# Four graph blocks on one core: the second attention with one block for each target tile

## The chip, the cores and the metric

The kernel runs on one core of a Trainium2 chip. The metric is the device time of one execution in microseconds (us); lower is better. The engines work in parallel, each through its own list of instructions in order, and wait for one another through semaphores: TensorE (PE) multiplies matrices into PSUM, ScalarE (ACT) applies functions, VectorE (DVE) does elementwise work and reductions, GpSimd (POOL) does elementwise work too, and SyncE (SP) issues transfers from memory.

## The reference, cut to what matters

A graph of 256 nodes with 768 features and 4352 edges goes through four blocks, each with a layer norm and a relu ahead of it and a residual add behind it. Blocks 0 and 1 are five layers of relation-wise graph convolution with two gates; they take the first 716 us. Blocks 2 and 3 each hold two graph attention layers. The second attention layer of block 2 is the one the change touches (one head, 256 features):

```python
def gat_conv(x, src, dst, W, a_src, a_dst, bias, heads):
    h = (x @ W).reshape(n, heads, -1)
    alpha_s = (h * a_src[None]).sum(-1)
    alpha_d = (h * a_dst[None]).sum(-1)
    e = jax.nn.leaky_relu(alpha_s[src] + alpha_d[dst], NEG_SLOPE)
    m = jax.ops.segment_max(e, dst, num_segments=n)
    e = jnp.exp(e - m[dst])
    denom = jax.ops.segment_sum(e, dst, num_segments=n)
    alpha = e / (denom[dst] + 1e-16)
    out = jax.ops.segment_sum(h[src] * alpha[:, :, None], dst, num_segments=n)
    return out.reshape(n, -1) + bias
h = jax.nn.relu(gat_conv(h, src, dst, W1, a_src1, a_dst1, b1, 4))
h = jax.nn.relu(gat_conv(h, src, dst, W2, a_src2, a_dst2, b2, 1))
h = jax.nn.relu(h @ Wm1 + bm1)
return h @ Wm2 + bm2
```

## The kernel before, in words

The 256 nodes are two tiles of 128 (t = 0, 1). With so few nodes an attention layer is dense: for every target tile and head a matrix of 128 targets by 256 sources holds a logit for each pair. `noedge_d` is -1e30 where a pair has no edge, and `cnt` counts how many edges a pair has. Every engine's program is written out by hand in one order; nothing plans or reorders it, and each helper first waits on a semaphore. A layer g (the change touches g = 1) takes these steps:

- `masks` (PE, L1620) puts the no-edge matrix into PSUM, `logit_rows` (PE, L1582) and `rows_hi`, `rows_lo` (ACT L675, DVE L2190) make the target and source terms of the logits, and `projection` (PE, L1591) makes h.
- `logits` (PE, L1630 and L1632 for one head) adds both terms to the mask in PSUM: the source term as one matmul over both target tiles (512 columns), the target term as one matmul of 256 columns for each tile.
- `leaky` (ACT, L935) takes the logits from PSUM to the buffer `attn` (`zb`) through the leaky relu, `negated_max` (DVE, L2215) takes the maximum of every target row, and `exponential` (ACT, L942) takes exp of each tile, 256 columns an instruction.
- `turn_weights` (PE, L1652) transposes `attn` in pieces of 128 x 128, `counted` (DVE, L2231) multiplies them by the counts on the way back to `attn`, and `weighted` (PE, L1668) multiplies them with h (and a column of ones, for the denominators), target tile d = 0 and then d = 1.
- `one_head_out` (DVE, L2254, L2255, L2262) divides and adds the bias, tile by tile, and `transpose_tile` (PE, L1547) turns the result for the two-layer perceptron behind it (L1718, L1726).

Which (tile, head) pairs go through such a step together is set by a table, and so are the PSUM banks that a block of them uses:

```python
BLOCKS = [[[(t, h) for h in range(4)] for t in range(NT)], [[(t, 0) for t in range(NT)]],
LOGIT_BANKS = [(0, 4), (0,), (4, 6, 4, 6), (4,)]
TURN_BANKS = [(6, 0), (1,), (0, 4, 6, 0), (5,)]
```

The second layer has a single block of both tiles, so that `leaky`, `negated_max` and `counted` are one instruction of 512 columns each. The copies of h from PSUM (`keep_h`, ACT L675 to `h_aug`) stand between them on ACT, and the second tile's `projection` stands between `logits` and `turn_weights` on PE. The last attention layer (g = 3) has the same form and stays as it is.

Of the kernel before, what the change touches and what calls it, by code (L numbers as in the profile page):

```python
# [16 lines left out]
P = 128  # L17
N = 256
NT = N // P
# [53 lines left out]
def kind_of(i, s):  # L73
    if s + 3 in FOLD_AT[i]:
# [32 lines left out]

BLOCKS = [[[(t, h) for h in range(4)] for t in range(NT)], [[(t, 0) for t in range(NT)]],
          [[(t, h0 + h) for h in range(4)] for t in range(NT) for h0 in (0, 4)], [[(t, 0) for t in range(NT)]]]
PBASE = [sum(len(p) for p in BLOCKS[:g]) for g in range(len(GAT))]  # L110
EBASE = [sum(len(b) for p in BLOCKS[:g] for b in p) for g in range(len(GAT))]
IN_CHUNKS = [6, 2, 6, 6]
LOGIT_BANKS = [(0, 4), (0,), (4, 6, 4, 6), (4,)]
TURN_BANKS = [(6, 0), (1,), (0, 4, 6, 0), (5,)]
SUM_BANKS = [(2, 4), (2, 4), (2, 4), (0, 6)]
# [16 lines left out]
def build(nc, x, ei, qT, consts, brows, gbias, gavec, W, out):  # L132
    ctx = ExitStack()
    with ctx:
# [48 lines left out]
        identb = sb("ident_b", [P, P], BF16)  # L183
# [249 lines left out]
        def logit_piece(g, u):  # L433

            n, b0 = len(BLOCKS[g][u]), LOGIT_BANKS[g][u]
            return ps[:, b0:b0 + n // 2, :], zb[:, u * 1024:u * 1024 + n * N].rearrange("p (b n) -> p b n", n=512)

        def turned_piece(g, u):

            n, b0 = len(BLOCKS[g][u]), TURN_BANKS[g][u]  # L440
            return ps[:, b0:b0 + n // 2, :]

# [230 lines left out]
        def _(act):  # L673
# [316 lines left out]
            rows_hi(1, 1)  # L990
            leaky(1, 0)
            keep_h(1, 0)
            exponential(1, 0)
            keep_h(1, 1)
# [55 lines left out]
        def _(pe):  # L1050
# [561 lines left out]
            def masks(g, u):  # L1612

                p = BLOCKS[g][u]
                b0 = LOGIT_BANKS[g][u]
                for b in range(len(p) // 2):
                    t = p[2 * b][0]
                    both = noedge_d[:, g // 2, :, :] if len(BLOCKS[g]) == 1 else \
                        noedge_d[:, g // 2, t, :].unsqueeze(1).broadcast_to([P, 2, N])
                    pe.matmul(ps[:, b0 + b, :].rearrange("p (h n) -> p h n", h=2), identb[:], both, start=True, stop=False)  # L1620

            def logits(g, u):

                p, b0 = BLOCKS[g][u], LOGIT_BANKS[g][u]
                pe.wait_ge(g_rows_lo, 2 * g + 2)
                for b in range(len(p) // 2):
                    both = ps[:, b0 + b, :].rearrange("p (h n) -> p h n", h=2)
# [67 lines left out]

            transpose_tile(0, gout, gout_ready, 0, 2, 3)
            masks(1, 0)
            logit_rows(1, 0)
            transpose_tile(1, gout, gout_ready, 0, 2, 7)
            projection(1, 0, 0, 1)  # L1700
            logit_rows(1, 1)
            projection(1, 0, 1, 2)
            logits(1, 0)
            projection(1, 1, 0, 2)
            turn_weights(1, 0)
            pe.wait_ge(g_h_copied, 4)
            pe.wait_ge(g_weights_ready, PBASE[1] + 1)
            for d in range(NT):
                weighted(1, d, 0, 1, SUM_BANKS[1][d], True)

# [99 lines left out]
        def _(dve):  # L1810
# [407 lines left out]
            def counted(g, u):  # L2218
# [4 lines left out]
                if len(BLOCKS[g]) == 1:  # L2223
                    c3 = cnt[:, g // 2, :, :]
                    w, e3 = (v.rearrange("p (s n) -> p s n", s=NT) for v in (w, turned_piece(g, u)[:, 0, :]))
                else:
                    t = p[0][0]
                    c3 = cnt[:, g // 2, :, t * P:(t + 1) * P].unsqueeze(2).broadcast_to([P, NT, 4, P])
                    w = w.rearrange("p (s h n) -> p s h n", s=NT, n=P)
                    e3 = turned_piece(g, u).rearrange("p s (h n) -> p s h n", n=P)  # L2230
                TT(w, e3, c3, ALU.mult).then_inc(g_weights_ready, 1)  # L2231
# [50 lines left out]
            rows_lo(1, 1)  # L2282
            negated_max(1, 0)
            counted(1, 0)
            for d in range(NT):
# [158 lines left out]
```

## Time and profile before

| what | before |
|---|---|
| median of three runs | 818.01 us |
| the three runs | 817.75, 818.01, 819.62 us |
| the profiled execution's own time | 819.71 us |
| its span (first to last instruction) | 817.8 us |
| TensorE busy | 774.5 us, 95% of the span |
| VectorE busy | 604.0 us, 74% |
| ScalarE busy | 424.5 us, 52% |
| GpSimd busy | 517.3 us, 63% |
| mean granted TensorE clock | 0.996 of full speed |

A busy share is a mean over the whole span, and says little about one stage. The second attention is 9 us of the 818, and there the engines take turns. For such a stage the chain of waits is the view to read: it goes from step to step along whatever the next step waited for, and the time at which one named instruction starts tells how long the stage was.

### The profile page before, as it was taken

The numbers are of one execution on the slowest core, as the hardware profiler recorded it, in microseconds if no ns is written. First come the engines' busy times: TensorE is split into PE (matmuls) and PEld (weight loads), VectorE is DVE, ScalarE is ACT, GpSimd is POOL, SyncE is SP. The second block draws the span as 40 slices with busy tenths as digits, with TensorE's granted clock in tenths as the row PEclk, the third lists the DMA queues.
The fourth block names the chain that finished last, engine by engine and source line by source line (L and its number), as shares of the span: only waits on it lengthen the run. The fifth ranks groups of instructions, "written<-read, shape, count | busy, mean of one in ns | idle before, by whom it ended". The sixth has DMA issues, their size and how long they took to land.

```text
span 817.8 us, 10580 instructions
## 1 busy us (share of the span) xinstructions
PE 774.5 (95%) x4192; PEld 643.2 (79%) x4196; DVE 604.0 (74%) x662; ACT 424.5 (52%) x507; POOL 517.3 (63%) x221
## 2 busy tenths in 40 slices
PE   7999999999988999998898989999999999998998
PEld 4669986776646699776666658999999999975897
DVE  8966249999999640789999987764696498565454
ACT  6424446777764342677676825434443453253741
POOL 0625619999998184699999955770785177805500
PEclk9999999999999999999999999999999999999999
DMA  9036526445332364270153328556356445350001
GB/s 367 30 80 234 162 73 178 91 138 155 115 116 78 118 232 152 56 200 4 65 193 116 115 79 292 175 194 227 117 161 213 167 153 203 109 232 0 2 1 39
DMA packets 24409, 111.01 MB, mean 136 GB/s; under 512 B 3620, under 2 KB 6180, under 8 KB 23976
## 3 DMA queue, kind: packets, MB, share of 16 engines
q1 hardware_dynamic: 23240, 104.24, 39.5%
q10 hardware_dynamic: 1120, 6.10, 1.9%
q8 instruction: 33, 0.54, 0.3%
q14 instruction: 16, 0.13, 0.0%
HBM read 100.63 MB, written 0.79 MB: 124 GB/s over the span
## 4 chain that ended last, share of the span: by engine, by line
PE 62%; POOL 16%; DVE 16%; ACT 3%; issue 2%; DMA 0%; DVEq 0%; ACTq 0%
PE ps L1094 27%; POOL prod L591 10%; DVE prod L1981 9%; PE ps L1060 8%; PE ps L1125 5%; PE ps L1607 3%; DVE qi_t L1999 3%; PE ps L1385 2%; POOL prod L594 2%; PE ps L1252 2%; PE ps L1273 2%; PE ps L1432 2%; POOL w_lo L579 2%; PE ps L1668 1%; ACT prod L808 1%
## 5 line engine op out<-in xcount | busy, mean ns | idle before, releaser
L579 POOL TENSOR_TENSOR w_lo<-w_raw,w_hi 128x1536 fp32r<-128x1536 f32 x49 | 183.3, 3752 | 142.8 <-ACT w_hi L675 142.6
L591 POOL TENSOR_TENSOR prod<-prod 128x1024 f32<-128x1024 f32 x94 | 222.7, 2391 | 27.1 <-DVE prod L1981 27.0
L808 ACT ACTIVATE prod<-ps 128x1024 f32<-128x1024 f32 x192 | 187.2, 1023 | 72.1 <-PE ps L1385 59.5
L1981 DVE TENSOR_TENSOR prod<-prod,ps 128x2048 f32<-128x2048 f32 x96 | 217.7, 2280 | 6.7 <-ACT prod L808 4.5
L675 ACT ACTIVATE w_hi<-w_raw 128x1536 fp32r<-128x1536 f32 x60 | 88.9, 1487 | 119.1 <-PE ps L1094 108.3
L1385 PE MATMUL ps<-sel_pair,h_and_q 128*128 128x512 f32 x384 | 129.2, 449 | 16.6 <-ACT prod L808 16.3
L1094 PE MATMUL ps<-w_hi,yt_hi 128*128 128x384 f32 x480 | 122.9, 336 | 0.1
L1094 PE MATMUL ps<-w_lo,yt_hi 128*128 128x384 f32 x480 | 121.9, 334 | 0.0
L1094 PE MATMUL ps<-w_hi,yt_lo 128*128 128x384 f32 x480 | 121.9, 334 | 0.0
L1385 PEld LDWEIGHTS ps<-sel_pair,h_and_q 128*128 128x128 f32 x384 | 67.2, 191 | 52.2 <-ACT prod L808 31.6
L1060 PE MATMUL ps<-w_raw,h_t 128*128 128x384 f32 x312 | 106.5, 486 | 0.0
L1094 PEld LDWEIGHTS ps<-w_lo,yt_hi 128*128 128x128 f32 x480 | 86.8, 188 | 0.0
L1094 PEld LDWEIGHTS ps<-w_hi,yt_lo 128*128 128x128 f32 x480 | 86.7, 188 | 0.0
L1094 PEld LDWEIGHTS ps<-w_hi,yt_hi 128*128 128x128 f32 x480 | 85.4, 188 | 0.8 <-POOL w_lo L579 0.8
L1060 PEld LDWEIGHTS ps<-w_raw,h_t 128*128 128x128 f32 x312 | 59.0, 190 | 34.2
L1869 DVE TENSOR_TENSOR ps<-ps,rinv 128x512 f32<-128x512 f32 x54 | 36.7, 694 | 55.5 <-PE ps L1125 54.9
L1432 PEld LDWEIGHTS ps<-prod,ident 128*128 128x128 f32 x464 | 57.6, 198 | 12.9 <-DVE qi_t L1999 6.3
L1432 PE MATMUL ps<-prod,ident 128*128 128x128 f32 x464 | 59.8, 284 | 6.8 <-POOL prod L591 6.7
L594 POOL TENSOR_TENSOR prod<-prod 128x512 f32<-128x512 f32 x45 | 58.3, 1295 | 3.5
L1999 DVE TENSOR_REDUCE qi_t<-prod 128x32 f32<-128x512 f32 (+1 forms) x67 | 58.9, 884 | 1.2 <-POOL prod L594 1.2
L675 ACT ACTIVATE yt_hi<-ps 128x512 fp32r<-128x512 f32 (+1 forms) x58 | 35.0, 611 | 40.9 <-DVE ps L1869 40.6
L1856 DVE TENSOR_TENSOR w_lo<-w_raw,w_hi 128x1536 fp32r<-128x1536 f32 x11 | 20.0, 1819 | 44.5 <-ACT w_hi L675 44.5
(254 smaller groups left out, 1103.8 us busy)
## 6 DMA issues: line engine op xcount, KB each, us to landing
w_raw<-weights SPq DMA_DIRECT2D x105, 768.0 KB, 4.4
wa_in<-weights SPq DMA_DIRECT2D x6, 768.0 KB, 5.9
w_gat<-weights SPq DMA_DIRECT2D x6, 768.0 KB, 8.0
w_query<-weights SPq DMA_DIRECT2D x3, 768.0 KB, 11.7
h_and_q<-stage_hi SPq DMA_DIRECT2D x24, 96.0 KB, 2.1
h_and_q<-stage_lo SPq DMA_DIRECT2D x24, 96.0 KB, 2.2
a_vec<-gat_vectors ACTq DMA_DIRECT2D x1, 2048.0 KB, 9.6
q_t<-queries ACTq DMA_DIRECT2D x1, 1536.0 KB, 11.5
```

The costliest lines, as they stand in the source:

```text
L579: pool.tensor_tensor(Wl[:, j, :], raw_slab(U, 0, j), Wh[:, j, :], ALU.subtract).then_inc(w_lo_by_pool, 1)
L591: pool.tensor_tensor(v[:, :, 0:32], v[:, :, 0:32], v[:, :, 32:64], ALU.add).then_inc(folded_once, 1)
L594: pool.tensor_tensor(v[:, :, 0:16], v[:, :, 0:16], v[:, :, 16:32], ALU.add).then_inc(folded_twice, 1)
L675: return act.activation(o, i, ACT.Copy)
L808: act.activation(slot_view(s)[:, :, 32 * u:32 * u + 32], args.rearrange("p b (n l) -> p (b n) l", l=LH), ACT.Sigmoid).then_inc(sigmoid_rea ...
L1060: return pe.matmul(ps[:, bank + h, 0:FH], left, raw_slab(U, c, k // 2)[:, o:o + FH], start=start, stop=stop)
L1094: mm = pe.matmul(ps[:, bank + h, 0:FH], Y[:, s, k, t * P:(t + 1) * P], Wx[:, j, c0:c0 + FH], start=False, stop=(last and k == KC - 1 and n ...
L1125: ins = pe.matmul(ps[:, 4 + j, kk * N:(kk + 1) * N], Hx[:, t, k * P:(k + 1) * P], A[:, t, v - 1, :], start=(n == 0), stop=(n == 3))
L1385: mm = pe.matmul(ps[:, bank + h, :], HQ[:, b, u, f * P:(f + 1) * P], SEL[:, h * 512:(h + 1) * 512], start=True, stop=True)
L1432: mm = pe.matmul(o, ident[:], slot_view(s)[:, :, 4 * k:4 * k + 4], start=(k == 0), stop=(k == 7))
L1981: TT(slot_view(s), slot_view(s), ps[:, 6, o:o + L].unsqueeze(1).broadcast_to([P, NB, L]), ALU.mult).then_inc(products_ready, 1)
L1999: dve.tensor_reduce(qiT[:, f, b * NB:(b + 1) * NB], terms, AX.X, ALU.add).then_inc(qi_ready, 1)
```

## The change

The table now gives the second layer two blocks, one for each target tile, with logits in banks 0 and 1 and transposed weights in banks 3 and 7. Each of `masks`, `logits`, `leaky`, `negated_max`, `exponential`, `turn_weights` and `counted` is called twice, for tile 0 and then for tile 1. On ACT the copy of h of the first tile now stands ahead of the leaky relus instead of behind. `weighted` waits for the weights of its own target tile instead of for the whole layer's. No transfer and no arithmetic is added or dropped.

```diff
-BLOCKS = [[[(t, h) for h in range(4)] for t in range(NT)], [[(t, 0) for t in range(NT)]],
+BLOCKS = [[[(t, h) for h in range(4)] for t in range(NT)], [[(t, 0)] for t in range(NT)],
...
-LOGIT_BANKS = [(0, 4), (0,), (4, 6, 4, 6), (4,)]
-TURN_BANKS = [(6, 0), (1,), (0, 4, 6, 0), (5,)]
+LOGIT_BANKS = [(0, 4), (0, 1), (4, 6, 4, 6), (4,)]
+TURN_BANKS = [(6, 0), (3, 7), (0, 4, 6, 0), (5,)]
...
             n, b0 = len(BLOCKS[g][u]), LOGIT_BANKS[g][u]
+            if n == 1:
+                return ps[:, b0, 0:N], zb[:, u * 1024:u * 1024 + N]
...
-            return ps[:, b0:b0 + n // 2, :]
+            return ps[:, b0:b0 + (n + 1) // 2, :]
...
             rows_hi(1, 1)
-            leaky(1, 0)
             keep_h(1, 0)
-            exponential(1, 0)
+            for u in range(2):
+                leaky(1, u)
+            for u in range(2):
+                exponential(1, u)
             keep_h(1, 1)
...
+                if len(p) == 1:
+                    pe.matmul(ps[:, b0, 0:N], identb[:], noedge_d[:, g // 2, p[0][0], :], start=True, stop=False)
...
+                if len(p) == 1:
+                    t, h = p[0]
+                    pe.matmul(ps[:, b0, 0:N], AR[:, t * P:(t + 1) * P], sel_dst[:, h:h + 1].broadcast_to([P, N]),
+                              start=False, stop=False)
+                    ins = pe.matmul(ps[:, b0, 0:N], sel_src[:, h, :], AR[:], start=False, stop=True)
...
             masks(1, 0)
+            masks(1, 1)
...
             logits(1, 0)
+            logits(1, 1)
             projection(1, 1, 0, 2)
             turn_weights(1, 0)
+            turn_weights(1, 1)
             pe.wait_ge(g_h_copied, 4)
-            pe.wait_ge(g_weights_ready, PBASE[1] + 1)
             for d in range(NT):
+                pe.wait_ge(g_weights_ready, PBASE[1] + d + 1)
                 weighted(1, d, 0, 1, SUM_BANKS[1][d], True)
...
-                    c3 = cnt[:, g // 2, :, t * P:(t + 1) * P].unsqueeze(2).broadcast_to([P, NT, 4, P])
+                    c3 = cnt[:, g // 2, :, t * P:(t + 1) * P].unsqueeze(2).broadcast_to([P, NT, len(p), P])
...
-                    e3 = turned_piece(g, u).rearrange("p s (h n) -> p s h n", n=P)
+                    if len(p) == 1:
+                        e3 = turned_piece(g, u)[:, 0, 0:N].rearrange("p (s h n) -> p s h n", s=NT, n=P)
+                    else:
+                        e3 = turned_piece(g, u).rearrange("p s (h n) -> p s h n", n=P)
...
-            negated_max(1, 0)
-            counted(1, 0)
+            for u in range(2):
+                negated_max(1, u)
+            for u in range(2):
+                counted(1, u)
```

The lists below show each instruction with what it writes and reads, its columns, and the semaphore it waits for. On PE, from the logits of the second attention (`sel_src`, `sel_dst` and `logit_rows` are their operands) to its weighted sums (`h_aug` by `attn`), the kernel before has:

```order
L1630 MATMUL ps<-logit_rows,sel_src 128x512 [waits g_rows_lo]
L1632 MATMUL ps<-sel_dst,logit_rows 128x256 x2
L1591 MATMUL ps<-w_raw,h_t 128x256 x2
L1652 MATMUL ps<-ident,attn 128x128 [waits g_exp_ready]
L1652 MATMUL ps<-ident,attn 128x128
L1652 MATMUL ps<-ident,attn 128x128 [waits g_exp_ready]
L1652 MATMUL ps<-ident,attn 128x128
L1668 MATMUL ps<-h_aug,attn 128x257 [waits g_weights_ready,g_h_copied]
L1668 MATMUL ps<-h_aug,attn 128x257 x3
```

And in the changed kernel, in the same place:

```order
L1634 MATMUL ps<-sel_dst,logit_rows 128x256 [waits g_rows_lo]
L1636 MATMUL ps<-logit_rows,sel_src 128x256
L1634 MATMUL ps<-sel_dst,logit_rows 128x256 [waits g_rows_lo]
L1636 MATMUL ps<-logit_rows,sel_src 128x256
L1595 MATMUL ps<-w_raw,h_t 128x256 x2
L1663 MATMUL ps<-ident,attn 128x128 [waits g_exp_ready]
L1663 MATMUL ps<-ident,attn 128x128
L1663 MATMUL ps<-ident,attn 128x128 [waits g_exp_ready]
L1663 MATMUL ps<-ident,attn 128x128
L1679 MATMUL ps<-h_aug,attn 128x257 [waits g_weights_ready,g_h_copied]
L1679 MATMUL ps<-h_aug,attn 128x257
L1679 MATMUL ps<-h_aug,attn 128x257 [waits g_weights_ready]
```

Three logit matmuls became four of 256 columns, each tile's pair complete by itself; the second tile's projection (`w_raw` by `h_t`) is still ahead of the transpositions; and the weighted sums of the second target tile have a wait of their own. On ACT, from the second piece of logit terms on, the kernel before has:

```order
L675 ACTIVATE logit_rows<-ps 40x128 [waits g_rows_ready]
L935 ACTIVATE attn<-ps 128x512 [waits g_logits_ready]
L675 ACTIVATE h_aug<-ps 128x256 [waits g_proj_ready]
L942 ACTIVATE attn<-attn,small 128x256 [waits g_max_ready]
L942 ACTIVATE attn<-attn,small 128x256
L675 ACTIVATE h_aug<-ps 128x256 [waits g_proj_ready]
```

And the changed kernel:

```order
L677 ACTIVATE logit_rows<-ps 40x128 [waits g_rows_ready]
L677 ACTIVATE h_aug<-ps 128x256 [waits g_proj_ready]
L937 ACTIVATE attn<-ps 128x256 [waits g_logits_ready] x2
L944 ACTIVATE attn<-attn,small 128x256 [waits g_max_ready] x2
L677 ACTIVATE h_aug<-ps 128x256 [waits g_proj_ready]
```

The copy of h moved ahead of the leaky relus, which are two of half the width, and each exponential waits for its own maximum. On DVE, from the second piece of logit terms to the first division, the kernel before has:

```order
L2190 TENSOR_TENSOR logit_rows<-ps,logit_rows 40x128 [waits g_rows_hi]
L2215 TENSOR_REDUCE small<-attn 128x2 [waits g_leaky_ready]
L2231 TENSOR_TENSOR attn<-ps,count 128x512 [waits g_exp_turned]
L2254 TENSOR_SCALAR small<-ps 128x1 [waits g_sums_ready]
L2255 RECIPROCAL small<-small 128x1 [waits vector_step]
```

And the changed kernel:

```order
L2204 TENSOR_TENSOR logit_rows<-ps,logit_rows 40x128 [waits g_rows_hi]
L2229 TENSOR_REDUCE small<-attn 128x1 [waits g_leaky_ready] x2
L2248 TENSOR_TENSOR attn<-ps,count 128x256 [waits g_exp_turned] x2
L2271 TENSOR_SCALAR small<-ps 128x1 [waits g_sums_ready]
L2272 RECIPROCAL small<-small 128x1 [waits vector_step]
```

One maximum and one product of 512 columns became two of each, and both maxima stand ahead of both products.

## Rows read from the trace of the kernel before

**Rows 1.** The page: busy time of each engine, share of the span.
```profile
PE 774.5 (95%) x4192; PEld 643.2 (79%) x4196; DVE 604.0 (74%) x662; ACT 424.5 (52%) x507; POOL 517.3 (63%) x221
```
**Rows 2.** Busy time by stretch: length, engines, granted clock, DMA share, GB/s.
```profile
core 0: us, PE busy (x) PEld busy (x) DVE busy (x) ACT busy (x) POOL busy (x), PEclk, DMA share, GB/s
741.00:745.38 4.38, 2.42 (x12) 1.52 (x12) 1.38 (x2) 2.05 (x5) 4.38 (x3) 1.00 0.00 0
```
**Rows 3.** Chain of waits, second attention: start us, us on the chain, what.
```profile
741.00 0.50 PE ps L1630
741.50 0.24 PE ps L1632 x2
...
741.75 0.61 ACT attn L935
...
742.38 0.70 DVE small L2215
...
743.11 0.52 ACT attn L942
...
743.67 0.85 PE ps L1652 x4
...
744.54 0.70 DVE attn L2231
...
745.38 1.12 PE ps L1668 x4
...
747.40 0.16 DVE small L2254
...
748.32 0.44 PE ps L1547 x2
```
**Rows 4.** Timeline, 741 to 749: start us, us, what; pieces off the chain.
```profile
741.33 0.38 PE L1632 MATMUL ps<-sel_dst,logit_rows 128*128 128x256 f32 x2
...
741.55 1.03 PE L1591 MATMUL ps<-w_raw,h_t 128*128 128x256 f32 x4
...
743.11 0.91 ACT L942 ACTIVATE attn<-attn,small 128x256 f32<-128x256 f32 x2 [0.48 <-DVE small L2215]
...
743.92 0.36 ACT L675 ACTIVATE h_aug<-ps 128x256 f32<-128x256 f32 x1
744.07 0.20 PEld L1652 LDWEIGHTS ps<-ident,attn 128*128 128x128 f32 x2 [0.20 <-ACT attn L942]
...
745.38 1.98 PE L1668 MATMUL ps<-h_aug,attn 128*128 128x257 f32 x8 [0.88 <-DVE attn L2231]
```
**Rows 5.** Groups by form, ACT and DVE, 715 to 818: busy us, mean ns.
```profile
L935 ACT ACTIVATE attn<-ps 128x1024 f32<-128x1024 f32 x6 | 5.9, 1024 | 5.1 <-PE ps L1638 5.1
L935 ACT ACTIVATE attn<-ps 128x512 f32<-128x512 f32 x2 | 1.2, 597 | 2.7 <-PE ps L1632 2.7
L1032 ACT ACTIVATE elu_t<-ps 128x256 f32<-128x256 f32 x1 | 0.4, 365 | 0.0
...
L2231 DVE TENSOR_TENSOR attn<-ps,count 128x1024 f32<-128x1024 f32 x6 | 7.2, 1218 | 3.2 <-PE ps L1652 2.4 <-PE ps L1650 0.8
L2215 DVE TENSOR_REDUCE small<-attn 128x4 f32<-128x1024 f32 x6 | 7.1, 1216 | 5.5 <-ACT attn L935 5.5
L2231 DVE TENSOR_TENSOR attn<-ps,count 128x512 f32<-128x512 f32 x2 | 1.4, 690 | 3.7 <-PE ps L1652 3.7
L2215 DVE TENSOR_REDUCE small<-attn 128x2 f32<-128x512 f32 x2 | 1.4, 688 | 3.1 <-ACT attn L935 3.1
```
**Rows 6.** Timeline of PE, logits of the first attention, back to back.
```profile
726.46 0.38 PE L1635 MATMUL ps<-sel_dst,logit_rows 128*128 128x512 f32 x1
726.67 0.40 PE L1638 MATMUL ps<-logit_rows,sel_src 128*128 128x256 f32 x2
```
**Rows 7.** Timeline, work that hangs on no step of the stage.
```profile
738.56 10.22 POOL L664 TENSOR_TENSOR w_gat_lo<-w_gat,w_gat_hi 128x1536 fp32r<-128x1536 f32 x3 [19.10 <-DVE g_out L2249]
...
759.93 0.57 PE L1607 MATMUL ps<-w_gat_hi,h_t_hi 128*128 128x384 f32 x2
```

## The prediction

> **What bounds the kernel now.** The page comes first: TensorE is busy for 95% of the span and GpSimd, VectorE and ScalarE for less [rows 1]. That is a mean over 818 us. The table of stretches comes next, for the 4.38 us from the first logit matmul of the second attention to its first weighted sum: TensorE 2.42 us, ScalarE 2.05, VectorE 1.38, no transfers, granted clock 1.00 [rows 2]. No engine is full there; GpSimd's 4.38 us belong to a later layer. What sets the length is read from the chain of waits, the third view: it goes from engine to engine, and each step handles both target tiles before the next step may begin [rows 3]. Logits end at 741.74, leaky relu at 742.36, maxima at 743.08, the first exponential at 743.63, four transpositions at 744.52, the counted product at 745.24, and the weighted sums begin at 745.38. The two tiles need nothing of one another in these steps. The timeline gives what lies beside the chain [rows 4], the groups by form how a duration goes with the width [rows 5].
>
> **What an instruction of 256 columns costs.** Apart from the exponentials, the trace of before has no such instruction of these steps. It has two wider forms of each [rows 5]. Leaky relu: 1024 ns for 1024 columns, 597 for 512, so 427 for 512 more columns, 214 for 256, and 597 - 214 = 383 ns for 256; another function of ScalarE from PSUM took 365 ns at that width. Maximum: 1216 and 688, so 688 - 264 = 424 ns. Counted product: 1218 and 690, so 690 - 264 = 426 ns. Bounds: no cheaper than half of the 512 form (0.30, 0.34, 0.35 us), and no dearer than the 512 form itself. I take the straight line, since two points of the same instruction give it.
>
> **The change part by part.** I follow target tile 0 through the changed lists, from the same start, 741.00, with the hops between engines as they stand in the chain (0.02 to 0.05 us, and 0.14 ahead of the weighted sums).
>
> - Logits. The first matmul of before, 512 columns after a wait, had the next behind it after 0.33 us [rows 4]; without a wait ahead that was 0.21, and a pair of 256 columns took 0.24, 0.12 each [rows 6]. So the start costs 0.12 more, and a first one of 256 columns takes 0.24. The second of tile 0 starts there, where the second and third of before began at 741.33 and 741.45; the end, 741.74, lies 0.29 behind the last start. Tile 0 ends at 741.24 + 0.29, about 741.52: 0.22 gained. Tile 1 ends about 741.75, as both did.
> - The copy of h that moved ahead of the leaky relu waits for a projection that PE issues ahead of the logits; ScalarE has nothing else then (it waits 741.0 to 741.75 on the chain), and the copy's 0.36 us [rows 4] end about 741.35, under the logits. If that cover were gone, it would cost up to those 0.36.
> - Leaky relu of tile 0: 741.54 to 741.92, against 742.36: another 0.22.
> - Maximum: 741.94 to 742.36, against 743.08: another 0.28.
> - Exponential: unchanged in form, 742.39 to 742.91.
> - Transposition. Before, all four had to be through, and the second pair waited for the second exponential: pairs began at 743.67 and 744.07 and ended together at 744.52 [rows 3, 4]. One pair is 0.45 us; tile 0's lies at 742.95 to 743.40: another 0.40 gained.
> - Counted product: 743.42 to 743.85, another 0.27; with 0.14 the weighted sums begin at 743.99.
>
> The sum is 0.22 + 0.22 + 0.28 + 0.40 + 0.27 = 1.39 us: 745.38 becomes 743.99.
>
> **Whether tile 1 holds it back.** Its pieces stand behind tile 0's on every engine. Leaky relu to 742.2 (the two exponentials of before show that a second one on ScalarE costs 0.40 more, 0.91 for two [rows 4]; for the leaky relu about 0.28), maximum to 742.75, exponential from 742.8 to 743.3, transpositions to 743.8, product to 744.25. PE reaches the second target's sums at 743.99 + 0.86 = 744.85 (two targets took 1.98, the first 1.12 [rows 3, 4]), 0.6 later. The new wait there is met; behind it stand only that target's matmuls and the transpositions for the perceptron, which need the divisions anyhow. The last copy of h, 0.36 us behind the second exponential, ends near 743.65, ahead of 743.99.
>
> From there the same instructions follow: division of target 0, at 747.40 that of target 1, the transposition of target 1 at 748.32 [rows 3]. All move by 1.39.
>
> Added at nothing: one mask matmul more (PE stands there waiting for the first transposed half, ahead of the logits); it would cost about 0.1 if it came late. Same columns in total for the logits; one more instruction on ScalarE, two on VectorE, in idle time. No transfer is issued or moved; SP has nothing between. GpSimd's low parts for the next layer start at 738.56, before the stage, take 10.22 us and are first needed at 759.93 [rows 7]; with that need 1.39 earlier, 758.54, they are still done ten microseconds ahead. What follows waits on PE, VectorE and ScalarE only, so the gain should last to the end.
>
> The profiled execution took 819.71 us, 1.9 beyond its span of 817.8; it becomes 818.3. It lay 1.70 above the median of the runs, 818.01, so I predict 818.01 - 1.39 = 816.6 us.
>
> **A rule that speaks against it.** The same groups give a fixed part: 597 - 427 = 170 ns a leaky relu, 688 - 528 = 160 a maximum, 690 - 528 = 162 a counted product [rows 5], paid twice now. The Trainium skill (Advanced Engine Details and Errata, The Read-Write Bubble) says that on ScalarE and VectorE the latency of memory shows between instructions and that tiles of 512 or 1024 elements are to be used. By that rule alone the stage gets longer by the fixed parts; by the chain these fall where the engines stand idle. The time by the rule is the last rival's.
>
> **The rivals.**
>
> 1. The half-width pieces cost as much as the whole. Then only the logits (0.22) and the transposition (0.40) are gained: 0.62, and 817.4 us. For it: no row has these forms at 256. Against it: both wider forms lie on a line, and 365 ns at 256 on ScalarE. At the other bound, half the 512 forms, the gain is 0.22 + 0.30 + 0.35 + 0.40 + 0.35 = 1.62, and 816.4.
> 2. The gain is lost behind the stage: something at 748 to 760 ends on its own schedule. Then 818.0. The one thing that runs by itself there is GpSimd's, with its 10 us to spare.
> 3. Slower: the tiles don't pass each other. If tile 0's next piece gets stuck behind tile 1's on an engine, both tiles go through each step and the fixed parts are added: 0.170 + 0.160 + 0.162 = 0.49, so 818.5. It decides where a piece of tile 1 ends later than the step that tile 0 needs next: on ScalarE if the second leaky relu (742.2) ends after the first maximum (742.36), 0.16 to spare; on PE if the second tile's projection, 1.03 us from 741.55 [rows 4], so to 742.58, ends after the first exponential (742.91), 0.33 to spare; on VectorE if the second maximum (742.75) ends after the first pair of transpositions (743.40), 0.65 to spare. All three hold by my numbers, the first narrowly; a miss there alone costs what it misses by, not the 0.49.
>
> **How the numbers follow.** Forecast, a gain between 1.1 and 1.65: 0.74. Rival 1: 0.13. Rival 2: 0.07. Rival 3: 0.06. The range starts from 816.4 and 817.4; the runs of before reach from 0.26 below to 1.61 above their median, so I go down by twice the 0.26 and a little more, to 815.7, and up over rival 2, to 818.1. The forecast's own range is 816.1 to 817.1. 0.3% of the time is 2.45 us, about what a measurement of this kernel can tell from no change. No case here is that large: the largest gain is 1.62, the largest loss 0.49. Only runs that scatter as those of before could carry it over. Faster by more: 0.08; within: 0.89; slower by more: 0.03.
>
> **What would show it.** In the profile after: the weighted sums of the second attention start about 3.0 us behind its first logit matmul instead of 4.38; leaky relu, maximum and product at 256 columns near 0.38, 0.42 and 0.43 us; the first transposition starting before the second exponential has ended; no idle time on PE between the two targets' sums; and the perceptron's first matmul, as everything behind it, earlier by the same amount. It would be wrong if the first exponential started more than 1.6 us behind the first logit matmul, if PE waited between the sums, or if the span shrank by less than the stage.

## The result: 0.2% faster, and told apart from no change

| what | before | after |
|---|---|---|
| median of 20 runs | 819.75 us | 817.83 us |
| lowest and highest | 817.75, 820.86 | 815.88, 819.32 |
| profiled execution | 819.71 (span 817.8) | 816.48 (span 814.7) |
| mean granted clock of it | 0.996 | 1.000 |

The ratio is 0.998, with a 95% interval of 0.9972 to 0.9988: the change takes 1.0 to 2.3 us off. The three runs of before known at the time of the forecast, with their median of 818.01, are among the 20; all 20 together lie 1.74 us higher.

Executions of one and the same kernel differ by some 3 us, with mean granted clocks from 0.995 to 1.000, so a stage is compared below by its length within a trace, counted from its own first matmul, and not by the clock of the page.

The page of after, busy time of each engine, answers to [rows 1]:

```profile
PE 771.4 (95%) x4195; PEld 640.1 (79%) x4198; DVE 605.2 (74%) x664; ACT 424.9 (52%) x508; POOL 517.8 (64%) x221
```

Nothing can be read from it but that VectorE has two instructions more and ScalarE one. The table of stretches of after says where to look; it answers to [rows 2], with the same columns. The first row reaches from the first logit matmul to the first weighted sum, the second from there to the transposition of the second target tile for the perceptron:

```profile
739.68:742.70 3.02, 2.43 (x13) 1.57 (x13) 1.32 (x4) 2.21 (x6) 3.02 (x2) 1.00 0.00 0
742.70:745.64 2.94, 2.41 (x10) 1.60 (x10) 1.86 (x7) 0.38 (x1) 2.94 (x2) 1.00 0.00 0
```

The stage takes 3.02 us where it took 4.38, a gain of 1.36. TensorE is busy as long as before in it (2.43 us against 2.42), in a shorter stretch. The second row is as long as the same stretch of before, 745.38 to 748.32 in [rows 3], also 2.94. The chain of waits of after through the stage (start, us on the chain, what) answers to [rows 3]:

```profile
739.68 0.38 PE ps L1634
...
740.22 0.39 ACT attn L937
...
740.63 0.43 DVE small L2229
...
741.09 0.52 ACT attn L944
...
741.65 0.45 PE ps L1663 x2
...
742.12 0.44 DVE attn L2248
...
742.70 1.12 PE ps L1679 x4
...
745.64 0.44 PE ps L1551 x2
```

Each step now handles one tile of 256 columns, and two transpositions stand where four stood. What the other tile does is read from the timeline of after (start, us, what, and in brackets the idle time before), which answers to [rows 4]:

```profile
739.67 0.38 ACT L677 ACTIVATE h_aug<-ps 128x256 f32<-128x256 f32 x1 [0.36 <-PE ps L1595]
740.22 0.66 ACT L937 ACTIVATE attn<-ps 128x256 f32<-128x256 f32 x2 [0.16 <-PE ps L1636]
740.25 1.02 PE L1595 MATMUL ps<-w_raw,h_t 128*128 128x256 f32 x4
740.63 0.74 DVE L2229 TENSOR_REDUCE small<-attn 128x1 f32<-128x256 f32 x2 [1.00 <-ACT attn L937]
741.09 0.91 ACT L944 ACTIVATE attn<-attn,small 128x256 f32<-128x256 f32 x2 [0.21 <-DVE small L2229]
741.65 0.84 PE L1663 MATMUL ps<-ident,attn 128*128 128x128 f32 x4 [0.38 <-ACT attn L944]
742.12 0.82 DVE L2248 TENSOR_TENSOR attn<-ps,count 128x256 f32<-128x256 f32 x2 [0.74 <-PE ps L1663]
742.70 1.98 PE L1679 MATMUL ps<-h_aug,attn 128*128 128x257 f32 x8 [0.21 <-DVE attn L2248]
```

On each engine the second tile's piece is done before the first tile's next one is due: there is idle time ahead of the first maximum, the first exponential, the first pair of transpositions and the first product. The eight matmuls of the two targets' sums follow without a gap.

### Where the spans differ

The spans differ by 3.1 us: 1.32 ahead of the stage, 1.36 in it, and 0.36 at the very end. The first part is no work of the change: the stage begins at 739.68 where it began at 741.00, and the table of stretches shows where before lost it. The two rows are one stretch of before and the same of after:

```profile
240.00:260.00 20.00, 16.28 (x72) 12.00 (x71) 18.22 (x14) 12.00 (x13) 19.63 (x11) 0.91 0.38 118
...
240.00:260.00 20.00, 16.10 (x76) 11.39 (x77) 19.26 (x15) 11.76 (x12) 19.84 (x11) 1.00 0.35 115
```

The mean granted clock is 0.91 in that execution of before, again 0.91 at 440 to 460 us, and 1.00 in both stretches of after. A second profile of after, below, has the 0.91 twice as well, and its stage begins at 741.02.

From 748.32 of before, 745.64 of after, the chains stand 2.68 us apart at every step until 809 us. Then after gains again. The timelines of ScalarE and VectorE in the last layer, first before, then after:

```profile
809.35 0.87 ACT L675 ACTIVATE g_hi<-ps 128x384 fp32r<-128x384 f32 x2 [3.87 <-PE ps L1607]
810.29 1.02 DVE L2375 TENSOR_TENSOR g_lo<-ps,g_hi 128x384 fp32r<-128x384 f32 x2 [1.49 <-ACT g_hi L675]
813.79 0.16 DVE L2254 TENSOR_SCALAR small<-ps 128x1 f32<-128x1 f32 x1 [0.88 <-PE ps L1803]
```
```profile
806.67 0.88 ACT L677 ACTIVATE g_hi<-ps 128x384 fp32r<-128x384 f32 x2 [3.87 <-PE ps L1611]
807.27 1.02 DVE L2394 TENSOR_TENSOR g_lo<-ps,g_hi 128x384 fp32r<-128x384 f32 x2 [1.13 <-ACT g_hi L677]
810.75 0.16 DVE L2271 TENSOR_SCALAR small<-ps 128x1 f32<-128x1 f32 x1 [0.60 <-PE ps L1817]
```

`g_lo` is VectorE's low part of h's right half, and waits for ScalarE's high part `g_hi`. In before it starts 0.94 us behind the start of the copies that it waits for, in after 0.60. TensorE waits for it: the first two of its matmuls that read these low parts take 0.90 us in before, with a wait for `g_lo` in them, and 0.54 in after. In the timeline of TensorE, first before, then after:

```profile
810.91 0.90 PE L1803 MATMUL ps<-g_lo,attn_hi 128*128 128x384 f32 x2
```
```profile
808.24 0.54 PE L1817 MATMUL ps<-g_lo,attn_hi 128*128 128x384 f32 x2
```

From the last transposition of the perceptron to the last division it is 65.47 us before (748.32 to 813.79) and 65.11 after (745.64 to 810.75). No line of the last layer was changed. What the change did to this instruction is that two more of VectorE's stand ahead of it.

So 1.36 and 0.36, 1.72 us, are what the traces show of the change; the medians are 1.92 apart, with 1.0 to 2.3 as the interval.

### The profile page after: what moved, and what is told of

It is laid out like the page before. It is cut to its first block, busy times and chain, and to the rows that moved or that the text cites. A ratio compares the mean times of both kernels' runs of the same rounds, so it can differ in the third digit from the quotient of the medians.

```text
span 814.7 us, 10588 instructions
## 1 busy us (share of the span) xinstructions
PE 771.4 (95%) x4195; PEld 640.1 (79%) x4198; DVE 605.2 (74%) x664; ACT 424.9 (52%) x508; POOL 517.8 (64%) x221
## 4 chain that ended last, share of the span: by engine, by line
PE 62%; DVE 19%; POOL 13%; ACT 3%; issue 2%; DMA 0%; DVEq 0%; ACTq 0%
PE ps L1098 28%; DVE prod L1995 11%; POOL prod L593 8%; PE ps L1064 8%; PE ps L1129 5%; DVE qi_t L2013 4%; PE ps L1611 3%; POOL prod L596 2%; PE ps L1389 2%; PE ps L1256 2%; PE ps L1277 2%; PE ps L1679 1%; PE ps L1436 1%; PE ps L1257 1%; PE ps L1326 1%
## 5 line engine op out<-in xcount | busy, mean ns | idle before, releaser
L1436 PEld LDWEIGHTS ps<-prod,ident 128*128 128x128 f32 x464 | 55.2, 191 | 14.4 <-DVE qi_t L2013 7.8
L1436 PE MATMUL ps<-prod,ident 128*128 128x128 f32 x464 | 57.5, 277 | 7.9 <-POOL prod L593 7.9
```

The lines of the kernel that those rows point to most:

```text
L1436: mm = pe.matmul(o, ident[:], slot_view(s)[:, :, 4 * k:4 * k + 4], start=(k == 0), stop=(k == 7))
```

## The experiments

For the stage, the theory was: the tiles run past each other, and each of the changed steps gives what the forecast's sum says; against it, that the gain came from one thing that came along (the wait for each target by itself, other banks). For the last 0.36 us: the place of `g_lo` in VectorE's list decides; against it, the head start from the stage does. For what lies between: GpSimd's low parts hold up VectorE's add of the perceptron's bias. The letters in the expectations belong to the experiment in which they stand.

### Both kernels once more

Before, unchanged:

> The kernel before, unchanged, for a second trace of it. Theory A (the change is worth its 1.36 us in the second attention, and the rest of the 3.1 us between the two profiled spans belongs to the execution, by its granted clock): the second attention takes 4.38 us from its first logit matmul to its first weighted sum again; where the granted clock of this execution is 1.00 in every stretch, the first logit matmul comes at about 739.7 us, as in the profile of the changed kernel, and the span is about 816.1; where the clock is lowered for a few us in the gates, as in the first profile of before, it comes near 741. Rival B (the change makes something earlier in the program faster too): 741.0 and 817.8 whatever the clock.

After, unchanged, with eleven runs:

> The changed kernel, unchanged, timed in five rounds. Theory A: the second attention takes 3.02 us again from its first logit matmul to its first weighted sum; time 1.4 us below before where the granted clocks agree (ratio about 0.998), and spans in two groups, by the granted clock, some 2 us apart, as in both kernels' twenty runs. Rival B (3.1 us, as the two profiled spans differ): ratio 0.996.

Before took 818.48 us with a span of 816.5 and a granted clock of 0.999. Its stage is 4.38 us long again (739.85 to 744.23), `g_lo` starts 0.95 us behind its copies (808.17, 809.12), and from the last transposition to the last division it is 65.43 us (747.17 to 812.60). After had a median of 817.96 of 11 runs against 819.97 of 15 runs of before: a ratio of 0.9976, interval 0.9967 to 0.9985. Its profiled execution had a clock of 0.995 and a span of 816.0. The chain of its stage:

```profile
741.02 0.38 PE ps L1634
...
744.03 1.12 PE ps L1679 x4
...
746.98 0.44 PE ps L1551 x2
```

The stage is 3.01 us long, `g_lo` starts 0.59 behind (807.98, 808.57), and the end piece is 65.08 us (746.98 to 812.06). This execution starts its stage at 741.02 as the first profile of before did at 741.00, and ends 1.8 us sooner: that is the 1.36 and the 0.36, between executions of about the same mean clock (0.996 and 0.995). Both gains belong to the program and not to an execution.

### The sums wait for both tiles

```diff
-                pe.wait_ge(g_weights_ready, PBASE[1] + d + 1)
+                pe.wait_ge(g_weights_ready, PBASE[1] + 2)
```

> The changed kernel, but the weighted sums of the first target tile wait for the products of both tiles. Theory A (every step of tile 0 is on the path): the two products of 256 columns take 0.82 us together and the first 0.44, so the sums begin 0.38 later, 3.40 us behind the first logit matmul, and everything behind them moves by 0.38. Rival (the sums of the second target set the end, and the first has room): the sums begin at 3.40, but the last transposition for the perceptron stays 5.96 us behind the first logit matmul.

818.51 us. The chain:

```profile
743.63 0.84 DVE attn L2248 x2
...
744.60 1.12 PE ps L1679 x4
```

The first sum comes 3.41 us behind the first logit matmul (741.19), against 3.02: the second product, 0.40, is on the path now. The perceptron's transposition stands 6.35 us behind the first logit (747.54), against 5.96, so nothing behind the sums gives the 0.40 back. The wait for each target by itself is worth 0.39 of the 1.36.

### Each half of the change alone

First the logits, leaky relu and maxima by tile, and the transposed weights of both tiles in one bank with one product of 512 columns:

```diff
+            if g == 1:
+                return ps[:, 3:4, u * N:(u + 1) * N]
...
-            for u in range(2):
-                counted(1, u)
+            dve.wait_ge(g_exp_turned, PBASE[1] + 2)
+            TT(..., ps[:, 3, :]..., cnt[:, 0, :, :]..., ALU.mult).then_inc(g_weights_ready, 2)
```

> Only the front of the change: masks, logits, leaky relu, maxima and exponentials by tile, but the transposed weights of both tiles in one bank and one counted product of 512 columns. Theory A (the gains of the steps add up): against the changed kernel 0.40 us for the second pair of transpositions and 0.27 for the wider product, so 3.02 + 0.67 = 3.69 us from the first logit matmul to the first weighted sum. Rival (a tile must go through all steps alone for any gain): about 4.4, as before the change.

Then the other way round: mask, logits, leaky relu and maximum for both tiles at once, and only transposition, product and sums by tile:

```diff
-            masks(1, 0)
-            masks(1, 1)
+            masks_both()
...
-            logits(1, 0)
-            logits(1, 1)
+            logits_both()
...
-                leaky(1, u)
+            act.activation(<both tiles>, ps[:, 0, :], ACT.Prelu, alpha=SLOPE).then_inc(g_leaky_ready, 2)
...
-                negated_max(1, u)
+            dve.tensor_reduce(small[:, 96:112:8], <both tiles>, AX.X, ALU.max, negate=True).then_inc(g_max_ready, 2)
```

> Only the back of the change: logits, leaky relu and maxima of both tiles in one instruction each as before, but transpositions, products and sums by tile. Theory A (the gains of the steps add up): against the changed kernel 0.22 us for the logits, 0.21 for the wider leaky relu and 0.27 for the wider maximum, so 3.02 + 0.70 = 3.72 us from the first logit matmul to the first weighted sum. With the run that kept only the front by tile (3.75), the two gains would be 0.66 and 0.63 of the whole 1.36. Rival (the front by tile is what lets the tiles overlap at all): about 4.3.

818.69 and 819.04 us. Two pieces of the chain of the first kernel, and two of the second:

```profile
743.84 0.02 DVEq L2304
...
743.91 0.70 DVE attn L2305
```
```profile
741.99 0.02 ACTq L994
...
742.05 0.61 ACT attn L995
```

With the front alone the stage is 3.75 us long (741.00 to 744.75), with the back alone 3.85 (741.24 to 745.09): gains of 0.63 and 0.53, 1.16 together as measured. Both kernels were a little slower than expected, by 0.06 and 0.13, and the rows show it: where my edit wrote a wait of its own, the chain has a sequencer's piece (DVEq, ACTq) in the hop, and the hop takes 0.10 and 0.09 us instead of 0.02, once in the first kernel and twice in the second (the other is ahead of the maximum). What makes that piece appear stays open. With the longer hops taken off, 0.08 and 0.14, the halves give 0.71 and 0.67, 1.38 together, against 1.36 of the whole: by these rows the gain is a sum of steps and no single trick.

### The second tile first, and one wait for both

```diff
-            turn_weights(1, 0)
             turn_weights(1, 1)
+            turn_weights(1, 0)
...
-                dve.wait_ge(g_exp_turned, PBASE[g] + u + 1)
+                dve.wait_ge(g_exp_turned, PBASE[g] + (2 if g == 1 else u + 1))
```

> The changed kernel, but TensorE transposes the second tile's weights ahead of the first's, and both products wait for both: tile 0 gets stuck behind tile 1 at one step. Theory A: the second exponential ends 0.40 us behind the first, two pairs of transpositions 0.43 each follow it, so tile 0's product starts 0.85 later than in the changed kernel and its sums begin 3.85 us behind the first logit matmul, still 0.5 under the kernel before. Rival 3 of the prediction (stuck tiles pay for both tiles and the fixed parts at every step): 4.9, slower than before.

817.96 us. Here tile 0 gets stuck behind tile 1 at one step: TensorE must wait for the second exponential before it turns anything. The chain:

```profile
742.02 0.67 PE ps L1663 x4
...
743.28 1.12 PE ps L1679 x4
```

The stage is 3.63 us long (from 739.65), not the 3.85 I had expected: the four transpositions take 0.67 when nothing makes the second pair wait, where I had counted them as two separate pairs. Against the 4.38 of before, a tile stuck at this one step costs 0.61 of the gain and not all of it: the second exponential's 0.40 and the second pair's 0.22 (0.67 where one pair takes 0.45). The prediction said of such a single miss that it costs what it misses by. Rival 3 as a whole, with tiles stuck at every step, is not tested by this.

### The same split in the last layer

```diff
-           ..., [[(t, 0) for t in range(NT)]]]
+           ..., [[(t, 0)] for t in range(NT)]]
...
-LOGIT_BANKS = [(0, 4), (0, 1), (4, 6, 4, 6), (4,)]
-TURN_BANKS = [(6, 0), (3, 7), (0, 4, 6, 0), (5,)]
+LOGIT_BANKS = [(0, 4), (0, 1), (4, 6, 4, 6), (4, 5)]
+TURN_BANKS = [(6, 0), (3, 7), (0, 4, 6, 0), (6, 7)]
```

Masks, logits, leaky relu, exponentials, transpositions, maxima and products are called for each tile there too.

> The changed kernel with the same change in the last attention layer (one head of 768 features): two blocks of one tile, two leaky relus, maxima and products. There TensorE has projections to do beside every step (it is on the chain without a break from 797.85 to 806.64 us). Theory A (splitting pays only where TensorE stands idle): from that layer's first logit matmul to its first weighted sum 9.24 us as in the changed kernel, within 0.1. Rival (splitting pays wherever these steps run): 0.6 to 1.4 us less.

818.45 us. The table of stretches from the last layer's first logit matmul to its first weighted sum, first after, then this kernel:

```profile
797.23:806.47 9.24, 9.24 (x56) 9.16 (x56) 4.67 (x6) 2.84 (x5) 0.00 (x0) 1.00 0.00 0
```
```profile
799.17:808.41 9.24, 9.24 (x57) 9.20 (x57) 4.79 (x8) 3.02 (x6) 0.00 (x0) 1.00 0.00 0
```

9.24 us in both, and TensorE is busy in all of it: it has 48 matmuls of the projection to do beside the attention (the chain runs through 18 and 30 of them). (The copy of the weights behind the product still takes both tiles at once there, but with TensorE full it is not what sets the 9.24.) The split gains 1.36 where the engines take turns and nothing where one of them is full.

### The end of the program: one instruction more, ahead or behind

Before, with one small instruction of VectorE ahead of the second attention's maximum, whose result nobody reads:

```diff
             rows_lo(1, 1)
+            dve.memset(small[:, 126:127], 0.0)
             negated_max(1, 0)
```

> The kernel before, with one more VectorE instruction that nothing needs (a memset of one unused column) just ahead of the maximum of the second attention, where VectorE stands idle. It is a test of the second gain: in both traces of before, the first low part of the last layer's right half (128x384) starts 0.42 us behind the semaphore wait ahead of it on VectorE, in the four of the changed kernel and its variants 0.07, and the time from the last perceptron transposition to the end is 69.3 to 69.5 us against 69.0 to 69.1. Theory C (the place of that instruction in VectorE's list decides it, and the change moved it by two): 0.07 here too, and the tail about 69.1, with the second attention unchanged at 4.38. Rival D (it hangs on the second attention's steps or on when they run): 0.42 and 69.4.

Before, with the same instruction behind the last layer's `g_lo`:

```diff
                    ALU.subtract).then_inc(g3_lo_ready, 1)
+            dve.memset(small[:, 126:127], 0.0)
             for d in range(NT):
```

> The kernel before, with the same needless VectorE instruction, but behind the low parts of the last layer's right half instead of ahead of the second attention. Theory C (the place in VectorE's list of the instruction that follows the semaphore wait decides): that place is as in the kernel before, so 0.42 us between the two again, against 0.06 with the extra instruction ahead, and from the last perceptron transposition to the end about 69.4 us. Rival D (any longer VectorE program, or a lucky execution, removes the stall): 0.06 and 69.0.

817.62 and 819.69 us. VectorE's timeline of the first, and of the second:

```profile
808.42 1.02 DVE L2376 TENSOR_TENSOR g_lo<-ps,g_hi 128x384 fp32r<-128x384 f32 x2 [1.13 <-ACT g_hi L675]
```
```profile
810.43 1.02 DVE L2375 TENSOR_TENSOR g_lo<-ps,g_hi 128x384 fp32r<-128x384 f32 x2 [1.48 <-ACT g_hi L675]
```

ScalarE's copies begin at 807.83 and 809.48, so `g_lo` starts 0.59 us behind them in the first kernel and 0.95 in the second. From the last transposition to the last division it is 65.08 (746.83 to 811.91) and 65.48 us (748.45 to 813.93). Their stages take 4.39 and 4.38 us as before's: there is no head start in either. The head start falls as the cause, since a kernel without it has the gain. The theory of the place stands: one instruction that does nothing, ahead of `g_lo`, takes 0.36 us away, and the same one behind it does not. The other traces agree: with one, two or four VectorE instructions more ahead of it than in before (nine traces of eight kernels) `g_lo` starts 0.59 or 0.60 us behind the copies, and with none more (three traces of two kernels) 0.94 or 0.95. So the wait hangs on which place in VectorE's list the instruction has. Why that place costs 0.36 us is not shown here and stays open.

### GpSimd's low parts without their wait

In after, VectorE's add of the perceptron's bias to x, shortly behind the second attention, takes 0.88 us longer than before. Its rows, first before, then after, then GpSimd's third low part of after:

```profile
749.14 1.82 DVE L2291 TENSOR_TENSOR x<-x,g_bias 128x768 f32<-128x768 f32 x2
751.95 0.56 DVE L2297 TENSOR_TENSOR x<-x,ps 128x384 f32<-128x384 f32 x1 [1.00 <-PE ps L1726]
```
```profile
746.46 2.70 DVE L2310 TENSOR_TENSOR x<-x,g_bias 128x768 f32<-128x768 f32 x2
749.27 0.56 DVE L2316 TENSOR_TENSOR x<-x,ps 128x384 f32<-128x384 f32 x1
```
```profile
744.04 3.44 POOL L666 TENSOR_TENSOR w_gat_lo<-w_gat,w_gat_hi 128x1536 fp32r<-128x1536 f32 x1
```

GpSimd ends at 747.48; the first of the two adds took 1.83 us and the second 0.95, where both took 0.95 before. GpSimd's low parts (`w_gat_lo`) are the next layer's weights less their high parts. In before GpSimd was through at 748.78 [rows 7], ahead of the adds at 749.14. To test that GpSimd holds the add up, its wait ahead of the low parts was taken out, so that they run earlier:

```diff
-            pool.wait_ge(gout_ready, 2)
             for j in range(3):
                 pool.wait_ge(w31_hi_ready, j + 1)
```

> The changed kernel, with GpSimd's low parts of the next layer's weights (three, 3.4 us each) starting as soon as their high parts are there, instead of behind the first attention's output. In the changed kernel the third of them runs until 747.47 us and meets the two adds of a bias to x on VectorE (128x768, from 746.46), which take 0.95 and 1.83 us instead of 0.95 each; VectorE's idle time behind them is down from 1.00 us to nothing to speak of. Theory A (the longer add comes from running beside GpSimd, and is still hidden): both adds 0.95 us, VectorE idle about 0.9 us behind them, and nothing on the path moves: from the last perceptron transposition to the perceptron's second half as before. Rival (the add is longer for another reason): 0.95 and 1.83 again. A price may show elsewhere: the first attention's outputs on VectorE (the bias add of 128x256, 0.42 us) then run beside GpSimd and may take up to twice as long, on the path.

823.03 us. The adds to x are back at 1.82 us, with 1.00 us idle behind them. But the low parts now run beside the first attention's output, whose add of the bias took 0.42 us each. GpSimd's first two parts, and VectorE's two adds:

```profile
734.91 3.44 POOL L665 TENSOR_TENSOR w_gat_lo<-w_gat,w_gat_hi 128x1536 fp32r<-128x1536 f32 x1 [14.98 <-ACT w_gat_hi L676]
738.30 3.62 POOL L665 TENSOR_TENSOR w_gat_lo<-w_gat,w_gat_hi 128x1536 fp32r<-128x1536 f32 x1
```
```profile
736.27 0.42 DVE L2259 TENSOR_TENSOR g_out<-ps,small 128x256 f32<-128x256 f32 x1
736.73 1.90 DVE L2265 TENSOR_TENSOR g_out<-g_out,g_bias 128x256 f32<-128x256 f32 x1
...
739.40 2.79 DVE L2265 TENSOR_TENSOR g_out<-g_out,g_bias 128x256 f32<-128x256 f32 x1
```

Each add with both inputs in SBUF lasts until 0.28 or 0.27 us behind the end of GpSimd's instruction (738.35 and 738.63; 741.92 and 742.19), and the multiplication at 736.27, of the same shape but with PSUM as one input, keeps its 0.42 beside GpSimd's first part. The add of x in after fits: it ended at 748.29, 0.81 behind GpSimd's end, where it takes 0.95 alone. The Trainium skill (SBUF — State Buffer, Who interferes with whom) says that a VectorE instruction with two inputs in SBUF contends with a GpSimd instruction that reads SBUF, that one with at most one such input, outside the two-port performance modes, does not, and that the port pair they share is an exclusive lock. The rows agree, with 1.90 and 2.79 us against 0.42, and with ends that follow GpSimd's.

The expectation had allowed these adds up to twice their time; they took 4.5 and 6.6 times. Together they are 3.85 us longer, and 3.26 of that is on the path: from the start of the first to the end of the second it is 5.46 us here (736.73 to 742.19) and 2.20 in the second profile of after (736.29 to 738.49), where VectorE waited 0.49 us for TensorE between them. So Theory A was right on the cause of the longer add and wrong in that nothing on the path moves. TensorE stood for most of the second add (1.29 us busy of 3.60), and the table of stretches of this kernel shows what it was granted then:

```profile
738.60:742.20 3.60, 1.29 (x8) 0.73 (x8) 3.50 (x6) 2.03 (x3) 3.54 (x2) 0.85 0.00 0
742.20:745.40 3.20, 3.15 (x10) 1.92 (x10) 0.98 (x4) 0.27 (x1) 3.20 (x1) 0.50 0.00 0
```

0.50 of full speed is the lower of the two levels, 1.2 GHz. From the second add's end to the stage it is 3.29 us (742.19 to 745.48) instead of 2.53 (738.49 to 741.02), and the stage, with a mean granted clock of 0.66, takes 3.65 us (745.48 to 749.13) instead of 3.02. The wait that was taken out is what keeps GpSimd off VectorE where it would cost most.

## Why the prediction was right here and wrong there

The sum for the stage held. The two steps that failed for the whole are these: "0.3% of the time is 2.45 us, about what a measurement of this kernel can tell from no change", which gave 0.89 to no difference, where medians of 20 runs have an interval of 0.08% to either side and show the kernel faster; and the two instructions more on VectorE, "added at nothing", which were worth 0.36 us. That 817.83 lies within 815.7 to 818.1 is luck: it is outside the forecast's own 816.1 to 817.1, and nearest to the 818.0 of rival 2, whose loss did not come about. Each point in turn:

**The stage: right.** Counted from the first logit matmul, tile 0's steps came as the sum had them:

| end of | forecast | measured |
|---|---|---|
| leaky relu | 0.92 us | 0.93 |
| maximum | 1.36 | 1.38 |
| exponential | 1.91 | 1.93 |
| first pair of transpositions | 2.40 | 2.42 |
| counted product | 2.85 | 2.88 |
| start of the weighted sums | 2.99 | 3.02 |

The straight line through two widths held at a third: 0.383, 0.424 and 0.426 us were estimated for 256 columns [rows 5], and the groups by form of after show:

```profile
L2248 DVE TENSOR_TENSOR attn<-ps,count 128x256 f32<-128x256 f32 x2 | 0.8, 425 | 0.7 <-PE ps L1663 0.7
L2229 DVE TENSOR_REDUCE small<-attn 128x1 f32<-128x256 f32 x2 | 0.7, 414 | 1.0 <-ACT attn L937 1.0
L937 ACT ACTIVATE attn<-ps 128x256 f32<-128x256 f32 x2 | 0.7, 382 | 0.2 <-PE ps L1636 0.2
```

Rival 1, half-width pieces at the price of whole ones, falls by these rows. The copy of h ended at 740.05, under the logits (to 740.19).

**Tile 1 does not hold tile 0 back: right, by the margins given.** By their ends, the second leaky relu is 0.18 us ahead of the first maximum (forecast 0.16), the second projection 0.34 ahead of the first exponential (0.33), the second maximum 0.73 ahead of the first pair of transpositions (0.65). Rival 3 did not come about; where tile 0 had to wait at one step it cost 0.61 of the gain.

**The last rival's fixed parts: there in each instruction, counted too high, and not on the path.** Two leaky relus of 256 columns are 764 ns by their durations where one of 512 is 597 [rows 5], 167 more, as the forecast's 170. But the second begins before the first has ended: the timeline of after has 0.66 us for both, 0.74 for the two maxima and 0.82 for the two products, against 0.60, 0.69 and 0.69 for one of 512. So the split keeps the engines 0.06, 0.05 and 0.13 us longer, 0.24 in all and not rival 3's 0.49, and that falls where they stand idle. (The prediction's own 0.28 for the second leaky relu had that overlap in it.) The Trainium skill (Advanced Engine Details and Errata, The Read-Write Bubble) asks for tiles of 512 or 1024 elements on ScalarE and VectorE; the trace agrees that each instruction has a fixed part, and the stage became 1.36 us shorter with 256 all the same.

**"All move by 1.39", "the gain should last to the end", "two on VectorE, in idle time" at nothing: wrong in the size of what follows.** Up to 809 us it held, and the stretch of 2.94 behind the sums is the same. But at the end 0.36 us more come off, from `g_lo`, which stands in no row that I had read. I had looked for what could eat the gain and had not asked what two more instructions on VectorE move in the rest of its list. The experiments with one more instruction show the place in the list as what decides; why it does stays open.

**"The one thing that runs by itself there is GpSimd's, with its 10 us to spare": wrong as a statement on what hangs on it.** The low parts' reader has those 10 us, but VectorE's add to x runs into the third of them, and that was 0.36 us away before (748.78 and 749.14). The loss, 0.88 us, fell into the 1.00 us that VectorE waited for the perceptron behind the adds, and cost nothing. 0.11 us of that cover are left (749.16 to 749.27), so rival 2 was close: an estimate from these rows is that a further gain in the stage is lost there beyond about 0.1 us, until GpSimd's work is moved.

**818.01 as the level: wrong.** 819.75 is the median of 20 runs. Of the 1.2 us by which 817.83 lies above the forecast of 816.6, the level makes +1.74, and the gain, 1.92 by the medians instead of 1.39, makes -0.53. The text itself had the warning: the profiled execution, 819.71, lay 1.70 above that median, and one of the three runs, 819.62, lay 1.61 above. Of the 20 runs 13 lie between 819.6 and 820.9 and 7 between 817.7 and 818.4, and two of the three were among the low ones.

**0.3% "about what a measurement of this kernel can tell": wrong.** From this came the 0.89 for no difference. The runs of one kernel scatter by 3 us, but medians of 20 against 20 have an interval of 0.08% to either side, and 11 against 15 one of 0.09%. A gain of 1.4 us, 0.17%, is twice that. The forecast set its own gain of 1.39 against a bound of 2.45 and so called it no difference, while the measured one, 1.0 to 2.3 us, stands clear of zero. With the same sum and that bound, the likeliest outcome should have read: faster, and measurably so.

## What to carry to other kernels

Where engines hand one chain of steps around and each stands idle most of the time, split the steps by the independent tiles: the fixed parts fall into idle time, and the gain is the sum, step by step, of what the first tile no longer waits for; where one engine is busy throughout, as TensorE in the last layer, the same split gave nothing. Before counting a gain as lasting, list what starts earlier with it and which running work of another engine it then meets on the same memory, not only who reads that work's result. And take the level and the resolution from as many runs as can be had: three runs gave a level that was 1.74 us off, as much as the whole gain.

## What the runs showed of the hardware that was not expected

- An instruction of VectorE started 0.36 us later at one place in the engine's list than with one, two or four more instructions ahead of it: 0.94 or 0.95 us behind the start of the copies that it waits for in three traces, against 0.59 or 0.60 in nine. The cause of it was not found.
- A VectorE add of 0.42 us with both inputs in SBUF took 1.90 and 2.79 us beside GpSimd subtractions of 3.44 and 3.62 us, ending 0.28 and 0.27 us behind them; a multiplication with one input from PSUM took no longer than alone.
- Four transpositions in a row take 0.67 us, where two pairs with a wait between take 0.84 to 0.85.
- Two leaky relus of 256 columns, 0.38 us each by their own rows, took 0.66 us back to back: the second began before the first had ended.
- A hop to ScalarE or VectorE is 0.02 us on the chain of the stage, and 0.09 to 0.10 where the chain has a sequencer's piece in it; to TensorE's transpositions it is 0.04, to its weighted sums 0.14.
